# A causal attention layer on eight cores: TensorE's way without branches around it, three slots for scores, one bank each for the rest of PSUM

## Chip, cores and metric

The kernel runs on the 8 cores of one Trainium2 chip. Each core computes 512 rows of the result, and no core talks to another. The metric is the device time of the slowest core, in microseconds. TensorE does the matmuls into PSUM (8 banks of 512 fp32 columns in each of 128 partitions), ScalarE the exponentials, VectorE masks, sums and norms, GpSimd some copies, SyncE issues the DMAs.

## The reference

```python
x = L0_attn_x                                  # (2, 2048, 256)
h = layernorm(x)
q, k = split(h @ W_attn);  v = h               # 16 heads of 16 channels
y  = softmax(causal(q k^T / 4)) v
e  = v[1:] - y[:-1]                            # the value that comes next, less y
qa = -leaky_relu(-q[1:] / 4, 0.02);  ka = sigmoid(0.02 * (h[:-1] @ W_k2) / 4)
y2 = tril(qa ka^T) e                           # linear attention, shifted by one row
x = x + layernorm(y @ W_proj + y2 @ W_proj)
x = x + layernorm(ffn(layernorm(x)))           # silu gate, 256 -> 768 -> 256
```

## The kernel before

**Work.** A core sees a window of 2048 rows that ends with its own 512. It runs through four query blocks of 512 rows (`STRETCH`; the last, its own, as two halves of 256 rows). A block or half has four groups `q` of four heads each (`GROUPS` = 20), and a group runs over the keys up to its diagonal in units: 128 keys by 512 queries, or two times 128 keys by 256 queries in the own block. The groups have 4, 8, 12, 7 and 8 units in the five stretches; `FIRST[q]` numbers a group's first unit, and `ALL` = 156. In the first three blocks only the sums for the linear attention are wanted in the end, in the own block the whole layer.

**A unit.** TensorE makes the scores of two pairs of heads, each pair a half unit of 128 x 1024 in two banks (`scores`, L957). ScalarE exponentiates each half into `probs` (L549). VectorE masks the diagonal (`mask`, L747). TensorE adds the values, two units later (`LAG`), into a bank of `o_ps` (`values`, L970). PSUM holds `s_ps` with four banks (two half units), `o_ps` with two (two groups in turn) and `aux` with two. `probs` holds three units.

**Steps.** All else is a list of steps (`schedule`, L95), each put behind the scores of a unit, in the same order on every engine: L, X, S, F, B, R normalise a later block, transpose it, project it to q, k and the ka features, and bound the scores; T transposes a group's sums, G adds a chunk state, A, M, Y are the own rows' linear attention, K and V its operands, P the output projection, E the norm behind it, N, U, D, Z the feed-forward part (six U's make the hidden layer, D goes back down). `bank_of` and `use_of` (L151) deal the steps to the two `aux` banks in turn; a step on TensorE waits until its bank's last step was read (L1023). `CONVERT` and the DMA queue follow the same units.

**VectorE's order.** In a group's third unit, `o_evac` (L740) copies the sums of the group before from `o_ps` to SBUF. The values of a group wait only for the copy of the group two before (L978).

**Maxima.** Scores are exponentiated without subtracting a maximum if a bound on them is safe. A flag per query block says if it isn't (`bounded`, L681). At the start of each block TensorE and VectorE read the flag and branch: `if slow > 0` they run `maxima(n)`, some 200 to 420 instructions for TensorE, else they jump over it (L1142 to L1149, L939 to L943). With these inputs the flag is 0 throughout.

## Time and profile before

| | us |
|---|---|
| median of 3 runs | 450.13 |
| lowest, highest | 448.59, 450.75 |
| the profiled execution | 449.08 |
| its span, slowest core | 447.3 |
| spans of all cores | 441.8 to 447.3 |

| engine | busy us | share of the span |
|---|---|---|
| TensorE, matmul | 392.5 | 88% |
| TensorE, weight load | 170.0 | 38% |
| VectorE | 224.2 | 50% |
| ScalarE | 304.2 | 68% |
| GpSimd | 60.6 | 14% |

The busy time of TensorE counts matmuls that overlap each other once, but their ends are modelled, so that a busy TensorE need not be at its peak. The chain that ended last is TensorE's for 64% of the span, ScalarE's for 11%, VectorE's for 10%, and for 10% "issue", time in which an engine waited for nothing that the profile shows. The mean granted clock of TensorE on the slowest core was 0.943 of full speed. The page's biggest wait that is not GpSimd's is ScalarE's for scores. The query blocks start at 34, 77, 153 and 260 us, the second half of the own block at 324, the tail at 408.

### The profile page before, as it was taken

What the parts mean: (1) busy time and instruction counts of PE and PEld (TensorE: products, weight loads), DVE (VectorE), ACT (ScalarE), POOL (GpSimd) and SP (SyncE); (2) the same over time, 40 slices, a digit from 0 to 9 for tenths busy, and PEclk for the clock granted to TensorE, in tenths of its full rate; (3) what the DMA queues carried; (4) which work ended last, traced back from release to release, by engine and by line L of the source; (5) the groups of instructions that cost most, each with busy time, mean ns of one, the idle gap of its engine ahead of it and who ended that gap; (6) DMA issues with size and microseconds to landing.
All of it is one profiled execution on the core that took longest, in us unless ns stands there. A gap on an engine that the chain in (4) does not pass through costs nothing.

```text
span 447.3 us, 8976 instructions; the slowest of 8 cores (441.8 to 447.3 us)
## 1 busy us (share of the span) xinstructions
PE 392.5 (88%) x3490; PEld 170.0 (38%) x3490; DVE 224.2 (50%) x594; ACT 304.2 (68%) x372; POOL 60.6 (14%) x74
## 2 busy tenths in 40 slices
PE   7859995999989799899989679999999997998882
PEld 2343342323334223234322124544545453545452
DVE  4682764665452655543643303133324778664545
ACT  1236673688868589778999658898895985583041
POOL 6021040301003111001400001110000003100010
PEclk9986998599999889999999959999999999999998
DMA  6767553002280102304103252311010000000000
GB/s 149 150 186 177 146 156 97 2 1 70 91 182 2 39 1 71 107 1 119 49 21 127 60 121 78 120 31 18 12 40 1 7 3 6 2 25 1 1 1 24
DMA packets 35561, 27.92 MB, mean 62 GB/s; under 512 B 10913, under 2 KB 34722, under 8 KB 35490
## 3 DMA queue, kind: packets, MB, share of 16 engines
q1 hardware_dynamic: 35506, 27.19, 23.1%
q8 instruction: 34, 0.56, 0.5%
q14 instruction: 21, 0.17, 0.1%
HBM read 16.69 MB, written 10.49 MB: 61 GB/s over the span
## 4 chain that ended last, share of the span: by engine, by line
PE 64%; ACT 11%; issue 10%; DVE 10%; DMA 4%; SPq 0%; ACTq 0%; DVEq 0%
PE o_ps L983 23%; PE s_ps L966 15%; ACT probs L555 8%; PE aux_ps L1038 6%; PE aux_ps L1065 4%; PE aux_ps L1046 3%; PE s_ps L1173 2%; PE aux_ps L1056 2%; PE aux_ps L1111 2%; DMA x_block<-in_x 1%; PE aux_ps L1120 1%; DMA q_stack<-parts_dram 1%; DVE e_padded L862 1%; PE aux_ps L1088 1%; DMA parts_dram<-parts_sb 1%
## 5 line engine op out<-in xcount | busy, mean ns | idle before, releaser
L555 ACT ACTIVATE probs<-s_ps 128x1024 f32<-128x1024 f32 (+3 forms) x312 | 273.1, 930 | 64.2 <-PE s_ps L966 62.2
L983 PE MATMUL o_ps<-probs,v_and_one 128*32 128x256 f32 (+3 forms) x1728 | 157.1, 462 | 3.5 <-DVE probs L754 2.6
L966 PE MATMUL s_ps<-q_stack,k_stack 52*128 52x256 f16 (+3 forms) x864 | 116.6, 321 | 26.9 <-issue 15.9
L966 PEld LDWEIGHTS s_ps<-q_stack,k_stack 52*128 52x128 f16 x864 | 33.8, 95 | 154.1 <-ACT probs L555 97.0
L754 DVE TENSOR_TENSOR probs<-probs,causal 128x256 f32<-128x256 f32 x128 | 52.3, 443 | 28.2 <-ACT probs L555 27.7
L983 PEld LDWEIGHTS o_ps<-probs,v_and_one 128*32 128x32 f32 x1728 | 41.8, 111 | 49.6 <-issue 35.7
L502 POOL TENSOR_TENSOR e_padded<-v_next,y_padded 128x256 f32<-128x256 f32 (+1 forms) x20 | 12.8, 642 | 214.2 <-DVE y_padded L769 197.0
L1038 PE MATMUL aux_ps<-xn_t,w_all 128*128 128x512 f32 x64 | 31.5, 618 | 0.2 <-ACT xn_t L573 0.2
L663 DVE SCALAR_TENSOR_TENSOR parts_sb<-aux_ps,part_scale,parts_sb 128x512 f16<-128x512 f32 x16 | 12.0, 750 | 22.7 <-ACT parts_sb L580 22.4
L899 DVE RECIPROCAL ka_exp<-ka_exp 128x256 f32<-128x256 f32 x12 | 20.3, 1724 | 4.8 <-issue 4.8
L580 ACT ACTIVATE parts_sb<-aux_ps,part_scale 128x512 f16<-128x512 f32 x16 | 11.0, 690 | 16.2 <-PE aux_ps L1038 16.2
L745 DVE COPY o_t<-o_ps 128x512 f32<-128x512 f32 (+1 forms) x20 | 11.6, 582 | 20.3 <-PE o_ps L983 20.1
L493 POOL TENSOR_SCALAR ka_tokens<-ka_exp,valid 128x256 f32<-128x256 f32 x16 | 14.7, 924 | 48.7 <-DVE ka_exp L899 32.6
L761 DVE TENSOR_SCALAR inv_sum<-aux_ps 128x16 f32<-128x16 f32 (+1 forms) x20 | 3.4, 171 | 31.7 <-PE aux_ps L1056 31.4
L1065 PE MATMUL aux_ps<-e_padded,ka_tokens 128*128 128x64 f32 x128 | 19.3, 291 | 0.0
L1065 PEld LDWEIGHTS aux_ps<-e_padded,ka_tokens 128*128 128x128 f32 x128 | 16.7, 199 | 3.8 <-issue 3.4
L1046 PE MATMUL aux_ps<-w_all,xn_t 128*128 128x256 f32 x64 | 17.4, 422 | 0.0
L912 DVE SCALAR_TENSOR_TENSOR local_products<-aux_ps,qa_unscale,before 128x512 f32<-128x512 f32 x16 | 12.0, 748 | 10.3 <-PE aux_ps L1079 9.6
L481 POOL TENSOR_SCALAR ka_exp<-ka_exp 128x512 f32<-128x512 f32 x6 | 9.2, 1530 | 53.1 <-ACT ka_exp L593 53.1
L1038 PEld LDWEIGHTS aux_ps<-xn_t,w_all 128*128 128x128 f32 x64 | 10.9, 191 | 11.9 <-issue 10.5
L597 ACT CAST x1n_t_hi<-aux_ps 128x512 f16<-128x512 f32 x2 | 1.2, 586 | 20.6 <-PE aux_ps L1103 20.6
L1046 PEld LDWEIGHTS aux_ps<-w_all,xn_t 128*128 128x128 f32 x64 | 12.8, 208 | 3.1 <-issue 1.1
(128 smaller groups left out, 334.7 us busy)
## 6 DMA issues: line engine op xcount, KB each, us to landing
parts_dram<-parts_sb SPq DMA_DIRECT2D x20, 256.0 KB, 2.9
k_stack<-parts_dram SPq DMA_DIRECT2D x16, 192.0 KB, 3.4
q_stack<-parts_dram SPq DMA_DIRECT2D x16, 192.0 KB, 3.9
parts_dram<-parts_sb SPq DMA_DIRECT2D x20, 128.0 KB, 3.1
x_block<-in_x SPq DMA_DIRECT2D x4, 512.0 KB, 6.3
xn_dram<-xn_block SPq DMA_DIRECT2D x4, 512.0 KB, 4.7
v_next<-xn_dram SPq DMA_DIRECT2D x12, 128.0 KB, 2.5
ka_stack<-parts_dram SPq DMA_DIRECT2D x4, 192.0 KB, 3.4
```

Of the source, the lines that this page charges most:

```text
L493: nc.gpsimd.tensor_scalar(kan[:, n % 2, i], kex[:, i], valid[:, tile:tile + 1], None, ALU.mult).then_inc(kan_ready, 1)
L502: nc.gpsimd.tensor_tensor(e[:, 0:k, :, 0:D], vnext[:, q % 2, 0:k].rearrange("p i (j d) -> p i j d", d=D), y[:, 0:k, :, 0:D], ALU.subtract) ...
L555: nc.scalar.activation(pr[:, unit % PRING, half, :, t0:t1], s_ps[:, 2 * half:2 * half + 2, t0:t1], ACT.Exp, scale=exp_scale).then_inc(prob ...
L663: last = nc.vector.scalar_tensor_tensor(hi_lo[:, s, 1], src, scale, hi_lo[:, s, 0], ALU.mult, ALU.subtract).then_inc(lo_ready, 1)
L754: nc.vector.tensor_tensor(tile, tile, causal[:].unsqueeze(1).to_broadcast([P, 2, P]), ALU.min).then_inc(masked, 1)
L899: nc.vector.reciprocal(kex[:, i], kex[:, i]).then_inc(inverse_ready, 1)
L912: nc.vector.scalar_tensor_tensor(am[:, c], bank.rearrange("p (j t) -> p j t", j=HG), usc[:], before[:].unsqueeze(1).to_broadcast([P, HG, P ...
L966: last = nc.tensor.matmul(s_ps[:, 2 * half + odd, at + t0:at + LEN[q]], ks[of, pair, chunk * P:(chunk + 1) * P], qs[of, pair, OFF[q] + t0: ...
L983: last = nc.tensor.matmul(o_ps[PAD * j:PAD * (j + 1), q % 2, t0:LEN[q]], va[:, chunk, v0:v0 + PAD], pr[:, unit % PRING, j // 2, j % 2, at ...
L1038: last = nc.tensor.matmul(bank, w[:, k, c0:c0 + P], xt[:, k], start=(k == 0), stop=(k == KT - 1))
L1046: last = nc.tensor.matmul(bank[:, i * C:(i + 1) * C], xt[:, k, tok], w[:, k, 0:C], start=(k == 0), stop=(k == KT - 1))
L1065: last = nc.tensor.matmul(bank[:, r * CG:(r + 1) * CG], kan[:, n % 2, c0 + c, m * P:(m + 1) * P], e[:, c, :, 0:D], start=(c == 0), stop=(c ...
```

## The change

It has five parts.

- TensorE's program is nested: a block's groups follow the flag's branch directly, in the case of a flag of 0. The flag of the next block is read inside the last unit of this block, between its two halves of scores. The way with maxima (`all_with_maxima`) stands in the `Else` branches and goes on to the end by itself, so the flags are made monotonic (`bounded`). VectorE's branches stay as they are.
- Scores take three slots of two banks (`SLOTS`), in turn.
- Sums of values have one bank (`o_ps`), so that the values of a group wait for the copy of the group before. All steps inside the units share one bank. The steps ahead of the units and behind them rotate over three, of which two are banks of the score slots. P and D are copied out of their bank before their moments are taken.
- Values of two units are issued together, in every second unit. `probs` has room for five units.
- The local products A of the own block move from the last two units of their group to the first two of the next one, but for the last group.

```diff
-PRING = 3
-LAG = 2
+PRING = 5
+SLOTS = 3
...
-            add(q, [(UNITS[q] - 2 + c, "A", (q, c)) for c in range(CPH)])
+            if q == GROUPS - 1:
+                add(q, [(UNITS[q] - 2 + c, "A", (q, c)) for c in range(CPH)])
+            else:
+                add(q + 1, [(c, "A", (q, c)) for c in range(CPH)])
...
+def place_steps():
+    banks, uses, turn = {}, [0] * 3, 0
+    for at, name, args in STEPS:
+        if name in BANKLESS:
+            continue
+        b = 0 if 0 <= at < ALL else turn % 3
+        turn += 1
+        uses[b] += 1
+        banks[name, args] = b, uses[b]
+    return banks
...
-        s_ps = ps("s_ps", [P, 4, BLK])
-        o_ps = ps("o_ps", [P, 2, BLK])
-        aux = ps("aux_ps", [P, 2, BLK])
-
-        tail_ps = o_ps[:, GROUPS % 2]
+        s_ps = ps("s_ps", [P, 2 * SLOTS, BLK])
+        o_ps = ps("o_ps", [P, BLK])
+        aux_ps = ps("aux_ps", [P, BLK])
+        aux = [aux_ps[:], s_ps[:, 5], s_ps[:, 4]]
+        tail_ps = s_ps[:, 3]
...
+                    if n:
+                        nc.vector.tensor_scalar(bound[:], bound[:], bsc[0:1], SAFE, ALU.mult, ALU.is_gt).then_inc(over, 1)
+                        dve.wait_ge(over, n)
+                        nc.vector.tensor_tensor(flag[:, n:n + 1], bound[:], flag[:, n - 1:n], ALU.max).then_inc(flag_ready, 1)
...
-                    nc.vector.tensor_copy(ot[:, 0:LEN[q]], o_ps[:, q % 2, 0:LEN[q]]).then_inc(o_read, 1)
+                    nc.vector.tensor_copy(ot[:, 0:LEN[q]], o_ps[:, 0:LEN[q]]).then_inc(o_read, 1)
...
-                            step_up(dve, "P", n)
+                            bank, done, use = taken("P", n)
+                            nc.vector.tensor_copy(x1[:].rearrange("p i c -> p (i c)"), bank).then_inc(done, 1)
+                            dve.wait_ge(done, use)
...
-                        step_up(dve, "D", n)
-                        moments(token_rows(bank), 2, z)
+                        bank, done, use = taken("D", n)
+                        if not tail:
+                            nc.vector.tensor_copy(a[:].rearrange("p i c -> p (i c)"), bank).then_inc(done, 1)
+                            dve.wait_ge(done, use)
+                        moments(src, 2, z)
...
-                    at_least(pe, probs_ready, 2 * unit + half - 1)
+                    slot = 2 * ((2 * unit + half) % SLOTS)
+
+                    at_least(pe, probs_ready, 2 * unit + half - SLOTS + 1)
+                    if unit == 1 and half == 0:
+                        for b in (1, 2):
+                            pe.wait_ge(read[b], OPENING_USES[b])
...
-                        at_least(pe, o_read, q - 1)
+                        at_least(pe, o_read, q)
...
+                def groups_of(n, load_next_flag):
+
+                    slow = None
+                    for q in range(NG * n, NG * n + NG if n < OWN else GROUPS):
+                        g = q % NG
+                        if g % 2 == 0 and q < NG * NQ:
+                            pe.wait_ge(k_in[n][g // 2], 32)
+                            pe.wait_ge(q_in[g // 2], 32 * n + 32)
+                        for u in range(UNITS[q]):
+                            scores(q, u, 0)
+                            if (FIRST[q] + u) % 2 and FIRST[q] + u > 2:
+                                values(FIRST[q] + u - 3)
+                                values(FIRST[q] + u - 2)
+                            if load_next_flag and g == NG - 1 and u == UNITS[q] - 1:
+                                slow = load_flag(n + 1)
+                            scores(q, u, 1)
+                            for name, args in steps_after(FIRST[q] + u):
+                                step(name, args)
+                    return slow
...
+                def attention(n, slow):
+
+
+                    with pe.If(slow < 1):
+                        after = groups_of(n, n < OWN)
+                        if n < OWN:
+                            attention(n + 1, after)
+                        else:
+                            tail()
+                    with pe.Else():
+                        all_with_maxima(n)
+
+                attention(0, load_flag(0))
```

## Rows read from the trace of the kernel before

**Rows 1.** Busy time by stage; the columns stand in the first line.

```profile
core 1: us, PE busy (x) PEld busy (x) DVE busy (x) ACT busy (x) POOL busy (x), PEclk, DMA share, GB/s
34.00:72.00 38.00, 36.94 (x247) 15.63 (x248) 22.04 (x53) 25.42 (x40) 6.25 (x6) 0.91 0.54 144
72.00:78.00 6.00, 0.88 (x9) 0.24 (x11) 2.05 (x5) 0.11 (x1) 0.83 (x1) 0.75 0.57 159
78.00:88.00 10.00, 9.89 (x53) 3.07 (x52) 7.46 (x6) 6.74 (x7) 3.37 (x4) 0.50 0.01 3
88.00:150.70 62.70, 59.31 (x434) 21.86 (x430) 30.32 (x86) 49.59 (x66) 7.52 (x8) 0.99 0.24 62
162.00:254.40 92.40, 86.03 (x627) 27.86 (x625) 44.20 (x100) 81.67 (x101) 11.50 (x12) 1.00 0.22 64
...
272.00:323.80 51.80, 49.78 (x704) 25.46 (x704) 16.63 (x49) 45.31 (x48) 5.67 (x7) 1.00 0.20 55
...
361.50:389.00 27.50, 24.00 (x288) 12.61 (x284) 21.81 (x37) 18.43 (x24) 5.84 (x11) 0.94 0.01 4
```

**Rows 2.** Waits: who for whom, us in total, times, longest.

```profile
ACT probs L555 <- PE s_ps L966: 62.2, 86, 6.0
...
PE s_ps L966 <- issue: 15.9, 4, 5.8
```

**Rows 3.** Timeline, first query block: start, us, engine, line [idle before, releaser].

```profile
34.03 1.03 PE L966 MATMUL s_ps<-q_stack,k_stack 52*128 52x512 f16 x4 [2.29 <-issue]
```

**Rows 4.** Timeline at the start of the second query block.

```profile
77.39 0.61 PE L966 MATMUL s_ps<-q_stack,k_stack 52*128 52x512 f16 x2 [5.12 <-issue]
...
78.45 1.75 DVE L899 RECIPROCAL ka_exp<-ka_exp 128x256 f32<-128x256 f32 x1 [4.02 <-issue]
...
88.93 1.94 ACT L555 ACTIVATE probs<-s_ps 128x1024 f32<-128x1024 f32 x2 [0.82 <-PE s_ps L966]
```

**Rows 5.** Timeline at the start of the third query block.

```profile
151.90 3.37 DVE L899 RECIPROCAL ka_exp<-ka_exp 128x256 f32<-128x256 f32 x2 [0.74 <-issue]
...
155.96 0.69 DVE L745 COPY o_t<-o_ps 128x512 f32<-128x512 f32 x1 [0.69 <-PE o_ps L983]
...
159.97 3.78 ACT L555 ACTIVATE probs<-s_ps 128x1024 f32<-128x1024 f32 x4 [1.27 <-PE s_ps L966]
```

**Rows 6.** Timeline at the start of the fourth query block.

```profile
259.69 0.61 PE L966 MATMUL s_ps<-q_stack,k_stack 52*128 52x256 f16 x4 [5.76 <-issue]
...
269.77 1.94 ACT L555 ACTIVATE probs<-s_ps 128x1024 f32<-128x1024 f32 x2 [0.89 <-PE s_ps L966]
```

**Rows 7.** Timeline of TensorE: two blocks of values, 512 and 128 queries.

```profile
174.72 1.07 PE L983 MATMUL o_ps<-probs,v_and_one 128*32 128x512 f32 x8
...
180.62 0.43 PE L983 MATMUL o_ps<-probs,v_and_one 128*32 128x128 f32 x8
```

**Rows 8.** Groups by shape: count, busy us, mean ns, idle before and releasers.

```profile
L555 ACT ACTIVATE probs<-s_ps 128x1024 f32<-128x1024 f32 x240 | 233.3, 1028 | 51.5 <-PE s_ps L966 50.3
...
L663 DVE SCALAR_TENSOR_TENSOR parts_sb<-aux_ps,part_scale,parts_sb 128x512 f16<-128x512 f32 x16 | 12.0, 750 | 22.7 <-ACT parts_sb L580 22.4
...
L580 ACT ACTIVATE parts_sb<-aux_ps,part_scale 128x512 f16<-128x512 f32 x16 | 11.0, 690 | 16.2 <-PE aux_ps L1038 16.2
```

**Rows 9.** Timeline: one step A and its reader; first U, its last reader.

```profile
360.04 0.39 PE L1079 MATMUL aux_ps<-qa_stack,ka_stack 48*128 48x128 f16 x4
...
360.46 0.75 DVE L912 SCALAR_TENSOR_TENSOR local_products<-aux_ps,qa_unscale,before 128x512 f32<-128x512 f32 x1 [0.93 <-PE aux_ps L1079]
...
362.69 0.27 PE L1111 MATMUL aux_ps<-x1n_t_hi,w_gate_sb 128*128 128x256 f16 x1
...
366.81 0.42 DVE L866 SCALAR_TENSOR_TENSOR w_int<-aux_ps,y_padded 128x256 f32<-128x256 f32 x1
```

**Rows 10.** The chain that ended last, in order of time: start, us, what.

```profile
389.92 2.79 PE aux_ps L1120 x24
```

**Rows 11.** Timeline of the end: TensorE's last matmul, the output's issue.

```profile
439.14 0.27 PE L1120 MATMUL aux_ps<-w_down_sb,half_hidden_lo 128*128 128x256 f16 x1
...
444.76 0.38 SPq L466 DMA_DIRECT2D out<-x1n  x1
```

More of the change, by code:

```diff
@@ L146 @@
 STEPS = schedule()
-USES = [(name, args) for _, name, args in STEPS if name not in BANKLESS]
+def place_steps():
[8 more added lines that the diff above has]
+    return banks
+PLACES = place_steps()
+OPENING_USES = [max([0] + [use for (at, name, args) in STEPS if at < 0 and name not in BANKLESS for (bank, use) in [PLACES[name, args]] if bank == b]) for b in range(3)]
 def bank_of(name, *args):
-    return USES.index((name, args)) % 2
+    return PLACES[name, args][0]
 def use_of(name, *args):
-    return USES.index((name, args)) // 2 + 1
+    return PLACES[name, args][1]
 def steps_after(unit):
@@ L568, in steps @@
                         if name != "V":
-                            bank, done = aux[:, bank_of(name, *args)], read[bank_of(name, *args)]
+                            bank, done = aux[bank_of(name, *args)], read[bank_of(name, *args)]
                         if name == "X":
@@ L816, in attended @@
                     tail = n == NS - 1
-                    sums = tail_ps if tail else aux[:, bank_of("P", n)]
+                    sums = token_rows(tail_ps) if tail else [x1[:, i, :] for i in range(CPH)]
                     if part == 0:
@@ L965, in scores, with values @@
                             of = slice(odd * ROW_HALF, odd * ROW_HALF + KROWS)
-                            last = nc.tensor.matmul(s_ps[:, 2 * half + odd, at + t0:at + LEN[q]], ks[of, pair, chunk * P:(chunk + 1) * P], qs[of, pair, OFF[q] + t0:OFF[q] + LEN[q]],
+                            last = nc.tensor.matmul(s_ps[:, slot + odd, at + t0:at + LEN[q]], ks[of, pair, chunk * P:(chunk + 1) * P], qs[of, pair, OFF[q] + t0:OFF[q] + LEN[q]],
                                                     start=True, stop=True)
                     last.then_inc(scores_up, 1)
-                def values(q, u):
-                    unit = FIRST[q] + u
+                def values(unit):
+                    q = max(p for p in range(GROUPS) if FIRST[p] <= unit)
+                    u = unit - FIRST[q]
                     pe.wait_ge(probs_ready, 2 * unit + 2)
@@ L1162, in _, with load_flag @@
-                for u in range(UNITS[-1] - LAG, UNITS[-1]):
-                    values(GROUPS - 1, u)
-                for name, args in steps_after(ALL):
-                    step(name, args)
-                    if name == "T":
-                        project(tail_ps, NS - 1, range(NG - 1))
-                    elif name == "Y":
-                        project(tail_ps, NS - 1, [NG - 1]).then_inc(a_up, 1)
-                        for i in range(KEEP_WARM):
-                            nc.tensor.matmul(s_ps[:, i % 4], wg[:, 0, 0:P], wg[:, 0, 0:BLK], start=True, stop=True)
+                def load_flag(n):
+                    pe.wait_ge(flag_ready, n + 1)
+                    return pe.value_load(flag[0:1, n:n + 1], min_val=0, max_val=1)
@@ new lines, in tail @@
+                def tail():
+                    for unit in (ALL - 2, ALL - 1):
+                        values(unit)
+                    for name, args in steps_after(ALL):
+                        step(name, args)
+                        if name == "T":
+                            project(tail_ps, NS - 1, range(NG - 1))
+                        elif name == "Y":
+                            project(tail_ps, NS - 1, [NG - 1]).then_inc(a_up, 1)
+                            for i in range(KEEP_WARM):
+                                nc.tensor.matmul(s_ps[:, i % 3], wg[:, 0, 0:P], wg[:, 0, 0:BLK], start=True, stop=True)
@@ new lines, in all_with_maxima @@
+                def all_with_maxima(first):
+                    for n in range(first, NQ):
+                        for m in range(KT):
+                            pe.wait_ge(k_in[n][m], 32)
+                            pe.wait_ge(q_in[m], 32 * n + 32)
+                        maxima(n)
+                        groups_of(n, False)
+                    tail()
[4 more added lines that the diff above has]
+                            attention(n + 1, after)
+                        else:
+                            tail()
+                    with pe.Else():
+                        all_with_maxima(n)
```

51 lines of the change are left out of this document (14 added, 37 removed).

## The prediction

> **What bounds the kernel now.** I read the busy time by stage first [rows 1]. No engine bounds the whole. In the stretch from 88 to 150.7 us TensorE is busy for 59.3 of 62.7 us and ScalarE for 49.6: TensorE bounds it. From 162 to 254.4 us they stand at 86.0 and 81.7 of 92.4 us, nearly level, so that what is lost there is lost in the hand-over between them. From 361.5 to 389 us, the units with the hidden layer, TensorE has 24.0 and VectorE 21.8 of 27.5 us and ScalarE only 18.4: a chain through all three. Then the waits [rows 2]: ScalarE stood idle 62.2 us for scores, 86 times, and TensorE stood for "issue", thus for nothing that a semaphore tells of, 15.9 us in four places. These four are the starts of the four query blocks, where TensorE reads the flag and jumps over the code for maxima: 2.29 us [rows 3], 5.12 us [rows 4], 5.76 us [rows 6], and by the difference 2.7 us at the third. The granted clock shows what follows: 0.50 from 78 to 88 us, the lower of the two levels, after that 5.12 us of idleness [rows 1].
>
> The reference for the sum is the profiled execution, 449.08 us; the median of the runs is 450.13, so 1.0 us above it.
>
> **1. TensorE without jumps.** The straight code now follows the branch, so a false flag costs no jump over hundreds of instructions. What is left is reading the flag. The nearest row for reading it is VectorE's: flag, branch and jump together cost it 0.74 us at the third block [rows 5]. In the new order TensorE reads it behind a pair of values, of about 2 us, which cover it. VectorE keeps its jumps, though, and it is late next:
> - First block: of 2.29 us of issue [rows 3] the read of the flag keeps up to 0.74, so scores come up to 1.5 earlier, if their operands and ScalarE are ready by then. Gain 1.0, bounds 0 and 1.5.
> - Second block: VectorE stands until 78.45 (4.02 us of issue), then has two reciprocals of 1.75 before it copies the sums of the group before, 0.69 [rows 4, 5]: about 82.9. Formerly the sums had two banks and nobody waited for that copy. Now the first pair of values of the new block waits for it. That pair, at the lower clock twice 1.86 (the full-clock time of a block of eight is 1.07, rows 7), ends near 86.7, and the second half of the fourth unit is exponentiated at 87.4 in place of 88.93 [rows 4]. Gain 1.5, where the idle time alone promises 5.
> - Third block: VectorE's stop is 0.74, then 3.4 of reciprocals and 0.7 of copy from 151.90 on: 156.1, values until 158, the same exponential at 158.4 (160 at the lower clock) in place of 161.8, the third of the four that begin at 159.97 [rows 5]. Gain 2.5.
> - Fourth block: no reciprocals stand there. ScalarE went idle at 254.4. With seven half units ahead of the copy and a VectorE stop between 0.7 and 4, the copy is done by 256 to 259.5, and the exponential that stood at 269.77 [rows 6] comes at 261 to 264. Gain 7 (6 to 9).
> Sum of the three later blocks: 11.
>
> **2. Three slots, five units of probabilities, pairs of values.** A half unit of exponentials costs ScalarE 0.93 (1.028 with the overlap, rows 8), a unit so 1.85. A block of values takes 1.07 for 512 queries and 0.43 for 128 [rows 7]: 0.213 for each 128 and 0.22 that doesn't shrink. One of two such fixed parts goes when two units come together, 0 to 0.22 for a pair; I take 0.2, 72 pairs. It counts only where TensorE bounds. The third slot lets TensorE put a step of 0.6 to 1 us between scores without ScalarE running dry. By stage [rows 1]: 88 to 150.7, 13 pairs less give 2.7, and some of the 3.4 of idleness, less the cost of part 3: 3. 162 to 254.4, bounded by ScalarE's 81.7, from 10.7 of slack I take 4.5 (some 0.35 at each of eight small steps, 0.5 at the entry of four heavy zones, less part 3). 272 to 323.8, 49.8 against 45.3: 2.5. From 323.8 to 361.5 and in the last group, with like patterns: 2.5. Sum 12.5, bounds 4 and 20.
> Where a group of the last block starts on an odd unit, its first values stand directly behind the last of the group before, and wait for VectorE's 0.42 copy: 0.7 us, four times at most, under ScalarE's buffered three halves; taken at nothing, 3 if that cover is thin.
>
> **3. One bank for everything else in the units.** A step now waits until the step before it is read. For a projection the reader is a ScalarE copy of 0.69 and then a VectorE operation of 0.75 [rows 8], 1.75 with the hand-overs. On the way from an odd to an even unit TensorE has only 0.5 us of scores to fill that, so it stands 1.2; the other way the values fill it. In the first block, where TensorE is busy for 36.9 of 38.0 us [rows 1], there are some 4 us of such waits against 1.6 of joined values: loss 2. In the later ones it is netted above.
> The hidden layer is the dear place. One of its six steps starts at 362.69 and its bank is read at 367.23 [rows 9]: 4.6 us, of which 0.9 is TensorE. Two banks let the next start 2.5 us after it. With one bank they add up: six times 4.6 is 27.6. In the same units come the local products, now moved there, whose step takes 360.04 to 361.2 [rows 9], 1.2 us and three of them ahead of the down projection: 3.6. Transpose and states are taken as one such each, 2.4, and the output step as two, 2.4, an estimate from the same rows. The down projection itself has 2.8 [rows 10]. Sum 38.8, against 362.69 to 392.71 in the trace, 30.0. VectorE's extra copy of 0.69 that frees the bank of the down projection is beside other work. Loss 8.8. TensorE then stands some 3 us twice and works for two thirds of the time, and the trace shows the lower level after less than that in the same place (0.94 over the stage, rows 1): 2.2 more, up to 11 if the lower level holds throughout. Loss 11, bounds 6 and 20.
>
> **4. The end.** The last block keeps its chain; three rotating banks give some tenths. But TensorE's program now ends inside four nested branches, and must jump four times over the code for maxima to come to the closing barrier. Its last matmul ends at 439.41 and the output is issued only at 444.76 [rows 11], in a span of 447.3: 7.9 us of cover. At 2.7 a jump, the cheapest of rows 2, four jumps need 10.8, at 5.8 they need 23. DMA queues are quiet there and the cheapest is the likeliest, or one below it as VectorE's 0.74. Taken at 1, bounds 0 and 15.
> The Trainium skill, "Runtime: NRT & Kernel Launch", section "Instruction fetch mechanics", says that a taken branch whose target lies outside the current two pages has to fetch it by DMA before it goes on. By that rule the straight way is right and the four closing jumps are wrong. The idle times of 5.12 and 5.76 us fall in with it, and VectorE's 0.74 shows a jump that does not pay.
>
> **Sum:** 449.1 - 1.0 - 11 - 12.5 + 2 + 11 + 1 = 438.6 against the profiled execution. With half of the distance to the median, 439.
>
> **Rivals.**
> - *The bank chain is dearer* (slower). All of part 3 with the lower clock through the hidden layer: the 9 us of part 3's own bound more, and 5 more for twelve projections whose VectorE reader is late behind masks. 439 + 14 = 453. It decides from the point where the bank waits cost 27 us over before; the low busy share of TensorE there speaks for it, the 1.00 of granted clock around it against.
> - *The closing jumps* (slower or same). Four at 4 to 5.8 us are 16 to 23 against 7.9 of cover: 8 to 15 later, 446 to 454.
> - *VectorE is not in the way.* Its stop of 4.02 in the second block is a matter of where its code lies and what DMA does just then (159 GB/s, rows 1); at 0.74 the copy is 3.3 earlier, and the clock stays up. With the hidden layer at its lower bound of 6 as well: 439 - 4 - 5 = 430.
> - *The change doesn't do what it says.* Flag and branch stop TensorE as long without a taken jump. Then the 11 of part 1 don't come: 450.
>
> **How the numbers follow.** Forecast 0.55, its own range 431 to 447 from the bounds of parts 2 and 3; dear banks 0.12; closing jumps 0.08; VectorE out of the way 0.17; no gain at the blocks 0.08. The range for 8 in 10 is 429 to 451. A difference of 0.5 per cent, 2.3 us, is about what this kernel's runs can tell from none. Faster by more: the forecast, the third rival and a part of the jumps, 0.78; within: 0.08; slower: 0.14.
>
> **What will show it.** The idle time of TensorE for issue at the later three block starts should be under 1 us, and a wait of its values for VectorE's copy of the sums should stand at the second. ScalarE's wait for scores should fall from 62 us, most of all in small steps of 0.3. The stretch from the first hidden step to the end of the down projection should grow from 30 to about 40 us, with TensorE waiting for VectorE's last operation. If it stays at 30, the total is 430; if TensorE's last branch ends after the output has landed, the end has cost. The prediction fails most easily in the size of part 3, whose chain is added up from undisturbed steps.

## The result and the profile after the change

The changed kernel takes 484.08 us (median, 482.06 to 484.6) where the kernel before takes 450.44 in the same comparison: a ratio of 1.0747, 95% interval 1.0687 to 1.0807. It is slower by 7.5 per cent. The forecast was 439.0 and the range 429 to 451; both are wrong, and so is the sign that held most of the chance.

The profiled execution has a span of 482.3 us against 447.3. TensorE's granted clock is 0.917 on this core over the whole span. First the busy time by stage. The lines answer to the first five and the last of [rows 1], but the second takes in the whole start of the second block, the fourth takes in the start of the third, and the last holds the hidden layer with its down projection:

```profile
core 2: us, PE busy (x) PEld busy (x) DVE busy (x) ACT busy (x) POOL busy (x), PEclk, DMA share, GB/s
37.30:82.00 44.70, 35.22 (x244) 15.81 (x243) 22.59 (x54) 25.15 (x41) 6.69 (x7) 0.92 0.40 107
82.00:92.00 10.00, 4.88 (x44) 2.06 (x46) 7.03 (x10) 6.68 (x8) 2.68 (x3) 0.96 0.31 93
96.00:160.20 64.20, 56.79 (x428) 22.16 (x424) 31.12 (x86) 47.51 (x66) 7.11 (x7) 0.97 0.22 60
160.20:271.00 110.80, 93.86 (x682) 32.46 (x680) 50.34 (x105) 86.79 (x109) 14.55 (x15) 0.92 0.19 57
...
377.50:423.60 46.10, 31.90 (x304) 18.10 (x304) 23.94 (x41) 17.69 (x23) 7.05 (x13) 0.78 0.01 3
```

The engines have no more work: over the whole span the page gives TensorE 388.1 us and ScalarE 298.5.

```profile
PE 388.1 (80%) x3490; PEld 183.6 (38%) x3490; DVE 227.1 (47%) x599; ACT 298.5 (62%) x372; POOL 61.0 (13%) x74
```

The same line of the kernel before has 392.5 and 304.2. The first block takes 44.7 us with TensorE busy for 35.2; before it took 38.0 with 36.9 busy [rows 1]. What has grown is the idleness of TensorE and ScalarE at once, and it sits in the first block, the second, the third and the hidden layer. The 6 us hole ahead of the second block [rows 1, second line] is gone. The waits say who stands for whom:

```profile
ACT probs L574 <- PE s_ps L999: 88.7, 65, 5.9
...
PE o_ps L1017 <- DVE o_t L770: 17.3, 9, 4.1
...
PE aux_ps L1145 <- DVE w_int L892: 3.0, 1, 3.0
```

ScalarE's wait for scores has risen from 62.2 us [rows 2] to 88.7, in fewer and longer pieces (65 in place of 86). The row of 15.9 us for "issue" has no successor: that part of the change works. New is TensorE's wait in its values for VectorE's copy of the sums (L770 writes `o_t`): nine times, 17.3 us, up to 4.1 at once. No values waited for that copy before.

Because single cores differ, I measured the length of each stage on one core, number 3, in every profile: from the start of the first exponential of the stage to the end of its last. Differences between kernels in the table below are worked out from those; they are no rows of a view.

| us, core 3 | block 1 | block 2 | block 3 | own, first half | own, second half |
|---|---|---|---|---|---|
| before | 37.2 | 72.4 | 100.9 | 62.4 | 83.2 |
| after | 44.6 | 77.7 | 110.7 | 62.2 | 107.9 |

That is 7.4 + 5.3 + 9.8 - 0.2 + 24.7 = 47.0 us more within the stages. Between them, at the starts of the three later blocks, ScalarE stood for 13.8 us before and stands for 0.5 after: 13.3 less. The balance is 33.7. Before the first exponential and behind the last another 2.4 are gained, so that core 3's span grows by 31.2 (442.2 to 473.4). That the medians differ by 33.6 is thus in part chance: they go by the slowest core, whose span is 5.1 above core 3's before and 8.9 after. On core 3 the loss is inside the blocks, and nearly all of the gain at their starts. Of the 24.7 of the last stage 16.1 lie in its hidden layer (28.8 to 44.8 on this core).

The starts of the second and of the fourth block, the lines that answer to [rows 4, 6], and the third's, which answers to [rows 5] (timelines):

```profile
82.14 0.82 PE L999 MATMUL s_ps<-q_stack,k_stack 52*128 52x512 f16 x6
...
87.01 3.37 DVE L928 RECIPROCAL ka_exp<-ka_exp 128x256 f32<-128x256 f32 x2 [2.65 <-issue]
...
90.37 0.68 DVE L770 COPY o_t<-o_ps 128x512 f32<-128x512 f32 x1
...
91.19 3.58 PE L1017 MATMUL o_ps<-probs,v_and_one 128*32 128x512 f32 x16 [4.15 <-DVE o_t L770]
...
95.14 1.02 ACT L574 ACTIVATE probs<-s_ps 128x1024 f32<-128x1024 f32 x1 [5.63 <-PE s_ps L999]
...
161.42 3.37 DVE L928 RECIPROCAL ka_exp<-ka_exp 128x256 f32<-128x256 f32 x2 [0.74 <-issue]
...
165.47 2.06 PE L1017 MATMUL o_ps<-probs,v_and_one 128*32 128x512 f32 x12 [1.14 <-DVE o_t L770]
...
275.94 0.69 DVE L770 COPY o_t<-o_ps 128x512 f32<-128x512 f32 x1 [4.40 <-issue]
...
276.78 3.64 PE L1017 MATMUL o_ps<-probs,v_and_one 128*32 128x256 f32 x32 [1.49 <-ACT probs L574]
...
281.00 1.02 ACT L574 ACTIVATE probs<-s_ps 128x1024 f32<-128x1024 f32 x1 [3.41 <-PE s_ps L999]
```

TensorE enters each block without a stop. At the second it then stands 4.15 us for the copy, which stands behind VectorE's own jump (2.65) and two reciprocals (3.37); the values that follow take 3.58 us for sixteen matmuls that take 1.92 elsewhere, and ScalarE starts the eighth half unit of the block only at 95.14. At the fourth the copy, held up by VectorE's jump (4.40), is done just before the values start at 276.78; the view puts their wait of 1.49 us down to ScalarE.

The same wait comes in the middle of blocks, where no flag is read. One of them (timeline, third block):

```profile
190.83 0.69 DVE L677 TENSOR_SCALAR q_leak<-aux_ps 128x512 f32<-128x512 f32 x1 [2.09 <-ACT parts_sb L599]
191.56 0.69 DVE L679 SCALAR_TENSOR_TENSOR qa_t<-aux_ps,q_leak 128x512 f32<-128x512 f32 x1
192.16 0.74 DVE L682 SCALAR_TENSOR_TENSOR parts_sb<-aux_ps,part_scale,parts_sb 128x512 f16<-128x512 f32 x1
...
193.05 0.69 DVE L664 TENSOR_REDUCE peak<-parts_sb 128x1 f32<-128x512 f16 x1
193.65 0.68 DVE L770 COPY o_t<-o_ps 128x512 f32<-128x512 f32 x1
194.48 3.64 PE L1017 MATMUL o_ps<-probs,v_and_one 128*32 128x512 f32 x16 [3.73 <-DVE o_t L770]
...
198.71 1.02 ACT L574 ACTIVATE probs<-s_ps 128x1024 f32<-128x1024 f32 x1 [5.24 <-PE s_ps L999]
```

VectorE's program has the copy in the third unit of a group, behind the readers of a projection. Those wait for ScalarE's half of the projection, which waits for TensorE. So TensorE's 3.73 us are the end of a chain that began with its own projection. ScalarE's 5.24 us follow from them: about 3.7 for the wait, and about 1.7 because the pair takes 3.64 in place of 1.92. The granted clock of TensorE in the two pairs that followed a wait (busy time by stretch) is at the lower of its levels:

```profile
91.20:94.70 3.50, 3.50 (x16) 0.64 (x16) 3.12 (x2) 0.00 (x0) 1.41 (x3) 0.52 0.00 0
194.50:198.00 3.50, 3.50 (x16) 0.64 (x16) 0.00 (x0) 0.00 (x0) 0.00 (x0) 0.50 0.42 111
```

Before those, TensorE had stood still for 4.15 and 3.73 us.

The hidden layer, which answers to [rows 9, 10] (timeline, and for the last line the chain that ended last, in order of time):

```profile
386.90 0.38 ACT L624 ACTIVATE e_padded<-aux_ps 128x256 f32<-128x256 f32 x1 [1.18 <-PE aux_ps L1145]
...
387.72 1.75 DVE L888 RECIPROCAL e_padded<-e_padded 128x256 f32<-128x256 f32 x1
...
389.96 0.42 DVE L892 SCALAR_TENSOR_TENSOR w_int<-aux_ps,e_padded 128x256 f32<-128x256 f32 x1
...
390.44 0.39 PE L1145 MATMUL aux_ps<-x1n_t_hi,w_gate_sb 128*128 128x256 f16 x1 [3.04 <-DVE w_int L892]
```
```profile
419.25 4.25 PE aux_ps L1154 x24
```

A hidden step begins at 385.82 and the next one at 390.44: 4.6 us, the number that the prediction took from [rows 9]. Where a local product or another step stands between two hidden ones it is 6.1 to 7.7 us, as the other step waits for the same bank. From the first hidden step, at 378.54, to the end of the down projection it is 45.0 us in place of 30.0 (28.8 on the seven other cores of the kernel before), with a granted clock of 0.78 over the stage, and the down projection itself takes 4.25 in place of 2.79 [rows 10].

The end, which answers to [rows 11]: TensorE's last matmul stands at 474.25 in a span of 482.3. With its 0.27 us it leaves 7.8 us to the end of the span, where it was 7.9 before. The time of that execution is 2.0 us above its span, before it was 1.8.

```profile
474.25 0.27 PE L1154 MATMUL s_ps<-w_down_sb,half_hidden_lo 128*128 128x256 f16 x1
```

### The profile page after: what moved, and what is told of

It is laid out like the page before. It is cut to its first block and busy times, and to the rows that moved or that the text cites. A ratio compares the mean times of both kernels' runs of the same rounds, so it can differ in the third digit from the quotient of the medians.

```text
span 482.3 us, 8977 instructions; the slowest of 8 cores (473.4 to 482.3 us)
## 1 busy us (share of the span) xinstructions
PE 388.1 (80%) x3490; PEld 183.6 (38%) x3490; DVE 227.1 (47%) x599; ACT 298.5 (62%) x372; POOL 61.0 (13%) x74
## 3 DMA queue, kind: packets, MB, share of 16 engines
q1 hardware_dynamic: 35506, 27.19, 20.7%
## 5 line engine op out<-in xcount | busy, mean ns | idle before, releaser
L574 ACT ACTIVATE probs<-s_ps 128x1024 f32<-128x1024 f32 (+3 forms) x312 | 267.6, 937 | 89.3 <-PE s_ps L999 88.7
L1017 PE MATMUL o_ps<-probs,v_and_one 128*32 128x256 f32 (+3 forms) x1728 | 149.9, 479 | 25.3 <-DVE o_t L770 17.3
L999 PE MATMUL s_ps<-q_stack,k_stack 52*128 52x256 f16 (+3 forms) x864 | 99.4, 310 | 14.0 <-ACT probs L574 13.4
L1017 PEld LDWEIGHTS o_ps<-probs,v_and_one 128*32 128x32 f32 x1728 | 52.4, 117 | 89.1 <-issue 44.2
L779 DVE TENSOR_TENSOR probs<-probs,causal 128x256 f32<-128x256 f32 x128 | 54.6, 458 | 39.5 <-ACT probs L574 38.8
L1072 PE MATMUL aux_ps<-xn_t,w_all 128*128 128x512 f32 x52 | 28.4, 672 | 3.8 <-DVEq L685 3.2
L682 DVE SCALAR_TENSOR_TENSOR parts_sb<-aux_ps,part_scale,parts_sb 128x512 f16<-128x512 f32 x13 | 9.7, 750 | 24.7 <-ACT parts_sb L599 24.7
L511 POOL TENSOR_SCALAR ka_tokens<-ka_exp,valid 128x256 f32<-128x256 f32 x16 | 14.8, 930 | 46.0 <-DVE ka_exp L928 27.3
L1099 PEld LDWEIGHTS aux_ps<-e_padded,ka_tokens 128*128 128x128 f32 x126 | 15.9, 195 | 8.4 <-DVEq L685 3.0
L599 ACT ACTIVATE parts_sb<-aux_ps,part_scale 128x512 f16<-128x512 f32 x13 | 8.9, 687 | 15.1 <-PE aux_ps L1072 14.9
L770 DVE COPY o_t<-o_ps 128x512 f32<-128x512 f32 (+1 forms) x20 | 11.5, 577 | 11.5 <-PE o_ps L1017 6.9
L1090 PE MATMUL aux_ps<-ident_f,o_t 128*128 128x128 f32 x64 | 12.6, 315 | 4.6 <-DVE o_t L770 2.1
L1080 PE MATMUL aux_ps<-w_all,xn_t 128*128 128x256 f32 x48 | 12.0, 392 | 1.8 <-DVEq L685 1.4
```

The lines of the kernel that those rows point to most:

```text
L511: nc.gpsimd.tensor_scalar(kan[:, n % 2, i], kex[:, i], valid[:, tile:tile + 1], None, ALU.mult).then_inc(kan_ready, 1)
L574: nc.scalar.activation(pr[:, unit % PRING, half, :, t0:t1], s_ps[:, slot:slot + 2, t0:t1], ACT.Exp, scale=exp_scale).then_inc(probs_ready, 1)
L779: nc.vector.tensor_tensor(tile, tile, causal[:].unsqueeze(1).to_broadcast([P, 2, P]), ALU.min).then_inc(masked, 1)
L999: last = nc.tensor.matmul(s_ps[:, slot + odd, at + t0:at + LEN[q]], ks[of, pair, chunk * P:(chunk + 1) * P], qs[of, pair, OFF[q] + t0:OFF[ ...
L1017: last = nc.tensor.matmul(o_ps[PAD * j:PAD * (j + 1), t0:LEN[q]], va[:, chunk, v0:v0 + PAD], pr[:, unit % PRING, j // 2, j % 2, at + t0:at ...
L1072: last = nc.tensor.matmul(bank, w[:, k, c0:c0 + P], xt[:, k], start=(k == 0), stop=(k == KT - 1))
```

## The experiments

The kernels ran in three groups, each with its own runs of the kernel before (medians 449.83, 448.72, 450.08), and the change itself in a fourth. To compare across groups I take the difference of two ratios times 450 us. "Ratio" is always that to the kernel before, with its 95% interval. The base of each edit is named; the diffs are shortened to what they change. In all of the kernels P and D are copied out of their bank early and the flags are monotonic, as in the change. What these two are worth was not run by itself.

### One part alone, on the kernel before

**TensorE's straight way alone.** TensorE's branches are nested as in the change, and it reads the next flag in the last unit of a block; slots, banks, values and A are those of before.

```diff
-                        with pe.If(slow > 0):
-                            maxima(n)
-                        (groups of n)
+                    with pe.If(slow < 1):
+                        (groups of n)
+                        (the next block, nested; at the last: tail())
+                    with pe.Else():
+                        (maxima of n, then the rest with maxima)
```

> The kernel before with one part of the change alone: TensorE's nested branches, in which a false flag costs no jump (with the monotonic flags, and P and D copied out of their bank early). PSUM, probabilities and the order of values are as before. Theory 1 (the banks made the change slow, the straight way is a gain that it hides): the idle time of TensorE for issue at the starts of blocks 2 to 4, 13.6 us before, falls under 2, the clock stays up there, sums have two banks so nobody waits for VectorE's copy: 450 - 17 = 433, between 428 and 438. Theory 2 (VectorE's own jump takes the place of TensorE's): under 5 us of gain, 445 to 450. Theory 3 (the four closing jumps at TensorE's end cost): the time from the output's issue to the end grows, by up to 15 us.

Measured: 431.37 us, ratio 0.9584 (0.9548 to 0.962), 18.7 us faster. ScalarE's wait for scores falls to 45.1 us, the granted clock is 0.973 to 0.985 on the cores. On core 3 ScalarE's 13.8 us between the blocks are down to 0.5, and the stages nearly keep their length (73.5 and 99.1 us for the second and third block, 72.4 and 100.9 before): most of the gain is at the starts. At the second block VectorE's own stop has become the later one (waits, then timeline):

```profile
ACT probs L584 <- PE s_ps L1009: 45.1, 78, 4.1
```
```profile
78.11 1.07 PE L1027 MATMUL o_ps<-probs,v_and_one 128*32 128x512 f32 x8
79.11 3.37 DVE L938 RECIPROCAL ka_exp<-ka_exp 128x256 f32<-128x256 f32 x2 [4.71 <-issue]
...
82.46 0.68 DVE L780 COPY o_t<-o_ps 128x512 f32<-128x512 f32 x1
...
83.29 1.09 PE L1100 MATMUL aux_ps<-ident_f,o_t 128*128 128x128 f32 x4 [3.79 <-DVE o_t L780]
...
84.95 1.02 ACT L584 ACTIVATE probs<-s_ps 128x1024 f32<-128x1024 f32 x1 [4.09 <-PE s_ps L1009]
```

The values at 78.11 run 4.4 us ahead of the copy, for which the pair of the change waited: with two banks of sums they need not wait. But the transposes of the sums (L1100) read what the copy writes. TensorE stands 3.79 us for it there, its granted clock is 0.50 from 83.3 to 88.5 us, and ScalarE stands 4.09 us. So VectorE's jump costs something at the second block with two banks too. Even so, the straight way is worth more than the forecast gave it, and it isn't what made the kernel slow.

**One bank for the steps in the units alone.**

```diff
-        b = turn % 2
+        b = 0 if 0 <= at < ALL else turn % 2
```

> The kernel before with one part alone: all steps inside the units use one PSUM bank, where they had two in turn (P and D are copied out of it early, as in the change). Jumps, slots, sums, values as before. Theory 1: this is the largest loss of the change, 15 to 30 us, of it 10 to 20 between the first step of the hidden layer and the end of the down projection; 465 to 480. Theory 2 (the pairs of values or the bank of sums are the loss): within 6 us of 450.

Measured: 477.32 us, ratio 1.0607 (1.0561 to 1.0652), 27.3 us slower. The hidden layer takes 43.4 us (377.53 to 420.88) in place of 30.0. A stretch around it by engine, and the second hidden step:

```profile
core 7: us, PE busy (x) PEld busy (x) DVE busy (x) ACT busy (x) POOL busy (x), PEclk, DMA share, GB/s
377.00:421.00 44.00, 32.59 (x316) 16.40 (x308) 24.20 (x44) 19.85 (x24) 6.86 (x13) 0.81 0.01 2
```
```profile
377.53 0.28 PE L1155 MATMUL aux_ps<-x1n_t_hi,w_gate_sb 128*128 128x256 f16 x1
...
381.66 0.42 DVE L902 SCALAR_TENSOR_TENSOR w_int<-aux_ps,y_padded 128x256 f32<-128x256 f32 x1
382.14 0.28 PE L1155 MATMUL aux_ps<-x1n_t_hi,w_gate_sb 128*128 128x256 f16 x1 [2.12 <-DVE w_int L902]
```

The first steps follow each other every 4.6 us again; the later ones, with other steps for the same bank between them, after 5.6 to 9.5. On core 3 each of the other four stages grows by 2.5 to 3.9 us as well.

**One bank for the sums alone.** Values stay two units behind their scores, one unit at a time.

```diff
-        o_ps = ps("o_ps", [P, 2, BLK])
+        o_ps = ps("o_ps", [P, 1, BLK])
...
-                        at_least(pe, o_read, q - 1)
+                        at_least(pe, o_read, q)
```

> The kernel before with one part alone: the sums of the values have one bank, so that a group's first values wait for VectorE's copy of the group before, which stays in the third unit of its order. Theory 1: values of a group come one unit after the last of the group before here, so that the wait stands at every group: 19 waits of 1 to 1.5 us, some of them longer where VectorE is behind with projections or reciprocals: 10 to 25 us, 460 to 475. Theory 2 (ScalarE's buffered halves cover it): under 4 us, 450 to 454.

Measured: 489.82 us, ratio 1.0866 (1.0796 to 1.0936), 39.0 us slower, well above what was expected, and with the pairs below the dearest of the single parts. It is the same wait as in the change, here 11 times (waits):

```profile
ACT probs L584 <- PE s_ps L1009: 103.3, 96, 6.3
...
PE o_ps L1027 <- DVE o_t L780: 29.0, 11, 4.9
```

ScalarE's wait grows by 41.1 us over [rows 2], more than TensorE's 29.0. TensorE comes back from each wait with values still to do, and ScalarE has its scores only behind them; and the granted clock has fallen (0.91 and 0.92 as the medians of the two dies, 0.95 before). The runs don't say how the 12 us divide between the two.

**Pairs of values and five units of probabilities alone**, with two slots.

```diff
-PRING = 3
+PRING = 5
...
-                            values(FIRST[q] + u - 2)
+                            if (FIRST[q] + u) % 2 and FIRST[q] + u > 2:
+                                values(FIRST[q] + u - 3)
+                                values(FIRST[q] + u - 2)
```

> The kernel before with one part alone: values of two units together in every second unit, and five units of probabilities. Two slots of scores, two banks of sums, two for steps, jumps as before. Theory 1: a pair saves under 0.1 us of TensorE, but with two slots ScalarE runs dry behind each pair: TensorE is away for 1.9 us and 0.3 of scores, ScalarE has 0.93 to 1.85 left, so some 0.5 to 0.9 us at each of 77 pairs, less what the saved hand-overs give: 0 to 30 us slower, 465 in the middle. Theory 2 (joining is a gain as such): 440 to 448.

Measured: 488.2 us, ratio 1.0852 (1.0798 to 1.0907), 38.3 us slower. Waits, and one pair in the timeline:

```profile
ACT probs L584 <- PE s_ps L1009: 105.7, 89, 3.3
...
PE s_ps L1009 <- ACT probs L584: 56.2, 95, 1.2
```
```profile
195.74 0.39 PE L1009 MATMUL s_ps<-q_stack,k_stack 52*128 52x512 f16 x2 [1.16 <-ACT probs L584]
196.05 1.93 PE L1027 MATMUL o_ps<-probs,v_and_one 128*32 128x512 f32 x16
197.91 0.39 PE L1009 MATMUL s_ps<-q_stack,k_stack 52*128 52x512 f16 x2
198.34 2.19 ACT L584 ACTIVATE probs<-s_ps 128x1024 f32<-128x1024 f32 x2 [0.84 <-PE s_ps L1009]
```

With two slots both engines stand in turn: TensorE for a slot (56.2 us in place of 9.6 before), then ScalarE for scores behind the pair. The pair takes 1.93 us and one half unit of exponentials 1.03 [rows 8]: a single buffered half doesn't cover it.

### One part undone, in the changed kernel

**Two slots.**

```diff
-SLOTS = 3
+SLOTS = 2
```

> The changed kernel with two slots of scores in place of three, all else as in the change (the steps ahead of and behind the units have two banks of their own in turn). Theory 1 (the third slot pays for the pairs: pairs alone cost 38 us with two slots): without it the pairs leave ScalarE dry again, 484 + 20 to 35 = 504 to 519. Theory 2 (the third slot is worth little beside the waits for banks, which stand on the path whatever ScalarE has buffered): 484 to 492.

Measured: 520.46 us, ratio 1.1612 (1.154 to 1.1684): 38.9 us slower than the change. TensorE's wait for a slot is that of the pairs alone (56.2 us there); ScalarE's is longer than there, as the single banks are in this kernel too:

```profile
ACT probs L584 <- PE s_ps L1009: 120.1, 91, 7.3
PE s_ps L1009 <- ACT probs L584: 55.9, 96, 1.2
```

The third slot takes back what the pairs cost with two (38.9 and 38.3 us). That is its worth in this company; nothing here shows that it would bring anything without pairs.

**Values of one unit at a time, three units late.**

```diff
-                            if (FIRST[q] + u) % 2 and FIRST[q] + u > 2:
-                                values(FIRST[q] + u - 3)
-                                values(FIRST[q] + u - 2)
+                            if FIRST[q] + u >= 3:
+                                values(FIRST[q] + u - 3)
```

> The changed kernel with the values of one unit in every unit, three units late, in place of two together; slots, banks and probabilities as in the change. Theory 1 (the one bank of sums is what makes the wait, and the pairs give VectorE a unit more for its copy): the first values of a group now stand one unit behind the last of the group before, so the wait grows at 19 groups by up to 1 us: 484 to 505. Theory 2 (TensorE's two units of values in one block keep everything behind them waiting, three slots or not): 464 to 478.

Measured: 469.1 us, ratio 1.0473 (1.0373 to 1.0574): 12.3 us faster than the change. The edit changes two things, the pairs and the delay, and they aren't separated here. TensorE still waits for the copy (20.7 us, 11 times), but ScalarE's wait falls from 88.7 to 70.1 us. A wait with only one unit of values behind it instead of two would explain that; it is argued and not shown.

**VectorE's copy of the sums one unit earlier.** Everything else is the change.

```diff
-                        if u == 2 and q:
+                        if u == 1 and q:
                             o_evac(q - 1)
```

> The changed kernel with VectorE's copy of a group's sums one unit earlier in its order: ahead of the steps of the group's second unit, thus ahead of the second reciprocal or projection there. Theory 1 (the wait of the values for the one bank of sums is VectorE's order of work, 17 us in nine waits on the slowest core): half of them go, 472 to 478. Theory 2 (VectorE then stands waiting for the last values and is late with the steps behind the copy, on whose one bank TensorE waits): 482 to 490.

Measured: 460.58 us, ratio 1.0284 (1.0226 to 1.0341): 20.8 us faster than the change, for one digit, and more than either theory gave. The waits:

```profile
ACT probs L584 <- PE s_ps L1009: 65.1, 56, 6.1
...
PE o_ps L1027 <- DVE o_t L780: 4.0, 2, 3.3
```

TensorE's wait for the copy falls from 17.3 us to 4.0, ScalarE's for scores from 88.7 to 65.1. On core 3 the third block goes from 110.7 to 101.6 us, near the length before the change (100.9), and the last stage from 107.9 to 101.0. The hidden layer stays at 45.2 us (354.96 to 400.14).

### What is left, and the best of it

**The straight way with values three units late**, one at a time, and five units of probabilities, on the straight way alone.

```diff
-PRING = 3
-LAG = 2
+PRING = 5
+LAG = 3
```

> The straight way alone (431.4) with five units of probabilities and values three units late, in place of three and two; two slots of scores, two banks each for sums and steps as before. Theory 1 (with two slots ScalarE is bound to TensorE by the slots, and later values free nothing): within 2 us of 431. Theory 2 (values late enough never wait for masks or ScalarE, and TensorE fills its gaps): 424 to 428.

Measured: 438.48 us, ratio 0.9773 (0.9696 to 0.9851), 8.5 us slower than the straight way with two, and outside what either theory gave. TensorE's transposes wait for the copy of the sums for 7.2 us where it was 6.7, which is no explanation. ScalarE's wait for scores is 50.7 us, 5.6 over the straight way alone. What makes values one unit later dearer isn't settled by these runs.

**Two banks for the hidden layer alone.** One bank for the steps, on the kernel before, but the steps of units 138 to 148 use two in turn.

```diff
-        b = 0 if 0 <= at < ALL else turn % 2
+        b = inside % 2 if 138 <= at <= 148 else 0 if 0 <= at < ALL else turn % 2
```

> The kernel with one bank for all steps in the units (477.3), but with two banks in turn for the steps of units 138 to 148, the hidden layer and the down projection. Theory 1 (about half of the 27 us of that one bank is the hidden layer's chain, 43.4 us in its trace against 30.0): 13 less, 464. Theory 2 (the loss is spread over all steps): 472 to 477.

Measured: 460.85 us, ratio 1.0233 (1.0185 to 1.0282): 16.8 of the 27.3 us of the single bank are back. The hidden layer starts at 377.0, its down projection at 403.0, and with that step's 2.8 us it takes 28.8 us, the length that seven of the eight cores had before.

**The straight way and one bank for the steps together.**

> Two parts together: TensorE's straight way (431.4 alone) and one bank for all steps (477.3 alone). If the two act in different places they add: 450 - 18.4 + 27 = 458.6, within 3. If the straight way only moves the idleness to the next wait for a bank: 465 to 470.

Measured: 461.57 us, ratio 1.0257 (1.0208 to 1.0305). The single bank costs 30.3 us on top of the straight way and 27.3 on the kernel before, so the two parts add up within 3 us. It is also, within the intervals, the time of the change with the early copy (1.0284).

**VectorE straight as well.** On the straight way alone, VectorE's program is nested in the same manner.

```diff
-                        with dve.If(slow > 0):
-                            maxima(n)
-                    (groups of n)
+                    with dve.If(dve_flag(n) < 1):
+                        (groups of n; the next block, nested)
+                    with dve.Else():
+                        (maxima of n, then the rest with maxima)
```

> TensorE's straight way alone (431.4), with VectorE's program nested in the same manner, so that neither jumps. Theory 1 (VectorE's jump still holds TensorE's steps at one block start, 3.2 us of waiting for the copy before a transpose, and the reciprocals behind it): 427 to 430. Theory 2 (with two banks of sums VectorE has time for its jumps): within 1 us of 431.4.

Measured: 427.78 us, ratio 0.9526 (0.9483 to 0.9569), with the next one the fastest of all: 5 per cent faster than before and 11 per cent faster than the change. VectorE still reads its flag where it did, and only the jump is gone. Its stop for issue ahead of the reciprocals falls from 5.4 us in the straight way alone to 0.3, and the 5.5 us ahead of the copy at the fourth block are gone. What TensorE's transposes wait for the copy falls from 6.7 us to 2.6 (waits):

```profile
PE aux_ps L1129 <- DVE o_t L785: 2.6, 3, 1.1
```

The second block takes 69.0 to 69.3 us on the eight cores where the straight way alone has 72.8 to 75.3. So VectorE's jump did cost time there. Over the whole kernel the step is 2.6 us with overlapping intervals, so that its size isn't certain.

**The same with the early copy.** Both engines straight, two banks for the sums, and the copy in the second unit of a group.

> The last one with VectorE's copy of a group's sums one unit earlier in its order. Two banks of sums, so no values wait for it. Theory 1 (the early copy was worth 24 us only because one bank of sums made values wait): within 1.5 us of the one without. Theory 2 (TensorE's transposes wait for the copy too): 2 to 4 us less.

Measured: 429.43 us, ratio 0.9514 (0.9466 to 0.9562), the same. Where the sums have two banks the place of the copy is worth nothing; where they have one it is worth 20.8 us. So those 20.8 us come from the single bank of sums and its late reader together, and not from the copy's place by itself.

## Why the prediction was wrong

The runs make a ladder from before to after, each step from the ratios times 450:

| step | us | forecast |
|---|---|---|
| TensorE straight | -18.7 | -12 |
| one bank for the steps in the units | +30.3 | +13, the rest netted in the next row |
| one bank of sums with the copy in time, third slot, pairs, five units, A moved | +1.2 | -12.5, net of those |
| the copy one unit later, as in the change | +20.8 | 0, at most 3 |
| the end | within the above | +1 |
| sum | +33.6 | -10.5 |

**The step that failed first is in part 2:** the first values of a group that wait for VectorE's copy, "taken at nothing, 3 if that cover is thin". It looked at two things that were both too narrow. It counted only groups of the last block that start on an odd unit, and it priced the copy at its own 0.42 us. The wait is for everything that stands ahead of the copy in VectorE's order, and in the third unit of a group that is the reader of a projection, which is late itself. The nine waits of 17.3 us are spread over all blocks, and moving the copy took 13.3 us of them away and 20.8 of the time. Part 1 of the prediction saw the same wait where it stands behind a jump, at each block start, but didn't carry it on to the groups in between. The experiment with one bank of sums alone shows the price where values come one unit sooner: 39.0 us.

**The second is the size of part 3's single bank.** The mechanism was right: a step every 4.6 us in the hidden layer, TensorE behind VectorE's last operation, the clock down. There 11 were forecast, the stage grew by 15.0 in the change, and two banks in that stage alone gave 16.8 back. The forecast's sum for the stage was 38.8 us, 8.4 of them for the other steps that share the bank there; it took 45.0. The clock accounts for a share of that: 0.78 over the stage, where the forecast allowed 2.2 us for it. The remaining 10.5 us fall on the blocks, where "netted" stood in the forecast for all but the first. So the rival with the dear bank chain had the place and the sign. Its point of decision was 27 us, and the runs give 27.3 to 30.3; its total of 453 was too low, as it kept all of part 2's gain.

**The third is part 2's gain.** Of 12.5 us no gain is seen: with the copy in time and the straight way and the single bank taken for themselves, the rest costs 1.2 us, which the intervals don't tell from nothing. (The 12.5 were net of what the single bank costs in the blocks, which the ladder has in the row above.) A pair is somewhat cheaper than two blocks: TensorE's next matmuls start 1.86 us after it (196.05 to 197.91 above) where they start 1.00 after a single block (174.72 [rows 7] to 175.72). That saves 0.14 us a pair, where 0.2 was taken. And pairs alone make the third slot necessary: 38.3 us lost without it, 38.9 taken back by it. The forecast put the slot's worth on the credit side and not the pair's need for it on the other. How the +1.2 divides among sums' bank, pairs, five units, slot and A stays open.

**Part 1** was right in its kind. Alone it brings 18.7 us where 12 stood, so it was too small. In the change the second block behaves as described: the copy at 90.37 behind VectorE's stop and reciprocals, the values waiting 4.15 us for it. Counted from the end of the last exponential of the block before, the eighth half unit's exponential starts after 16.8 us in the kernel before and after 13.1 in the change (slowest core of each): 3.7 gained, for 1.5 forecast. At the third it is 11.1 and 8.8, 2.3 for 2.5; at the fourth 15.4 and 9.9, 5.5 for 7. The three together are 11.5 for 11, so for the change its size was about right. For the straight way alone no such price was forecast. There core 3 gains 13.3 us between the blocks and 1.8 in the third block and in the first half of its own, and loses 1.1 in the second, where TensorE's transposes stand for VectorE. The slowest core, by which the time goes, comes 3 us nearer to core 3 besides (5.1 us above it before, 2.1 after).

**Part 4** was taken at 1 and cost nothing. From the end of TensorE's last matmul to the end of the span it is 7.8 us after and 7.9 before. With the 2.0 us from there to the time of the execution (1.8 before) that speaks against the rival that would have put the end 8 to 15 us later. The Trainium skill ("Runtime: NRT & Kernel Launch", section "Instruction fetch mechanics") has a taken branch outside the current two pages wait for a fetch. For the jumps at the block starts the runs agree as far as the stop goes: 15.9 us of TensorE's idleness went with them, and VectorE's 5.4 fell to 0.3. What is fetched meanwhile they don't show. For the four closing ones they show only that what they cost stays within the 7.8 us behind the last matmul.

**The rival of VectorE out of the way** was wrong: in the change VectorE's stop is 2.65 and 4.40 us. What the change would gain without it wasn't run. On the straight way alone the second block is 3.5 to 6.3 us shorter without it, counted over the cores of both kernels. That the change doesn't do what it says is ruled out by the missing row for issue.

## What to carry to other kernels

When a buffer goes from two to one, price the wait by what stands ahead of its reader in the reader's own program order, waits included, and not by the reader's duration: here 0.69 us of copy cost 20.8. Then ask whether that reader can be issued sooner; one unit earlier was a one-digit edit. A change that frees a resource in one place (a third slot) and takes it from two others (sums and steps) has to be tried part by part, as the one good part here, the straight way, was worth 18.7 us and was buried under 52. And two banks for the sums don't free everything from the copy: the step that reads the copied sums still waits for it.

## What was not expected of the hardware

- A jump of the same kind stopped VectorE for 0.7 us at the third block in every kernel that has it, and for 2.0 to 5.3 at the second. At the fourth, where a stop shows in the traces of TensorE's straight way, it is 3.8 to 5.7. DMA moved 93 GB/s in the stretch of the second block's start, at 82 to 92 us, but none of these runs separates its traffic from where the code lies.
- A wait of 3.7 to 4.2 us by TensorE was followed by values of 3.58 and 3.64 us, at a granted clock of 0.52 and 0.50, where 1.92 is usual. So such a wait cost its length and about 1.7 us more.
- Four nested branches with their closing jumps left the end of the span where it was, 7.8 us behind the last matmul.
- With one bank of sums alone ScalarE's idleness grew by more than TensorE's waits for the copy (41.1 for 29.0 us).
- With two banks of sums and TensorE straight, VectorE's jump still stopped TensorE for 3.79 us at the second block, by way of the transposes.
